# Batches of 424 nodes in place of 400 in a graph-network kernel, and a mask load placed four batches later

**Profiler page.** How to read it: one execution, slowest core, us unless ns; L and a number is a source line. 1 busy time by engine, 2 the same in 40 slices (tenths; PEclk the granted TensorE clock), 3 DMA queues, 4 the chain that set the end, 5 groups by cost and what they waited for, 6 DMA issues and landing times.

```text
span 3365.2 us, 74835 instructions
## 1 busy us (share of the span) xinstructions
PE 3062.3 (91%) x20161; PEld 2577.8 (77%) x20161; DVE 2405.2 (71%) x6311; ACT 1795.0 (53%) x3665; POOL 2014.8 (60%) x2013
## 2 busy tenths in 40 slices
PE   5665799999999999799999998999999899999998
PEld 4554577777777777688888887888888788888886
DVE  7000698888888888566666665666666589999998
ACT  1111477777777777344444443444444356666666
POOL 0000776555555540477777776777777677777775
PEclk6555799999999999899999999999999999999999
DMA  5554566655656554588878776777887778887776
GB/s 162 172 171 151 158 181 180 192 164 174 189 153 194 170 168 131 164 224 225 225 222 225 222 217 189 224 222 224 226 222 225 195 202 225 222 216 216 217 214 174
DMA packets 643913, 660.03 MB, mean 196 GB/s; under 512 B 65318, under 2 KB 543335, under 8 KB 643645
## 3 DMA queue, kind: packets, MB, share of 16 engines
q1 hardware_dynamic: 579034, 526.45, 52.1%
q0 software_dynamic: 64736, 132.11, 17.5%
HBM read 426.61 MB, written 231.68 MB: 196 GB/s over the span
## 4 chain that ended last, share of the span: by engine, by line
POOL 42%; PE 19%; issue 18%; SPq 9%; DMA 6%; DVE 4%; ACT 1%; POOLq 1%; DVEq 0%; ACTq 0%
POOL rows_b L1385 41%; SPq L453 6%; PE bank L995 3%; DMA resid_rows<-fres_b 3%; PE bank L1001 2%; PE bank L1005 2%; PE bank L1011 2%; PE bank L986 2%; PE bank L1026 2%; PE bank L975 2%; PE bank L980 2%; PE bank L976 2%; SPq L457 1%; PE bank L1022 1%; POOL frows_b L957 1%
## 5 line engine op out<-in xcount | busy, mean ns | idle before, releaser
L1385 POOL DMA_INDIRECT rows_b<-y_table,idx_b x1500 | 1468.0, 979 | 618.9 <-issue 448.1
L957 POOL DMA_INDIRECT frows_b<-hs_table,fidx_b x500 | 539.4, 1079 | 669.8 <-DVE fidx_b L1097 293.9
L1591 DVE TENSOR_TENSOR pre_b<-bank,rows_b 128x512 f32<-128x512 f32 x375 | 257.7, 687 | 331.2 <-issue 237.4
L1488 PE MATMUL bank<-z_b,to_slot 128*128 128x128 f32 x3000 | 411.9, 281 | 57.5 <-DVE pre_b L1591 56.5
L1480 PE MATMUL bank<-psi_dst_s,xt_b 128*128 128x128 f32 x3000 | 404.7, 279 | 32.7 <-DMA xt_b<-xT 15.3
L1488 PEld LDWEIGHTS bank<-z_b,to_slot 128*128 128x128 f32 x3000 | 367.2, 193 | 75.8 <-issue 65.1
L1585 DVE TENSOR_SCALAR to_node<-iota_row,dloc_c,invdeg_c 128x128 f32<-128x128 f32 x1500 | 422.6, 366 | 0.0
L1541 ACT COPY agg_b<-bank 128x400 f32<-128x400 f32 x375 | 181.8, 485 | 420.6 <-PE bank L1496 420.6
L1496 PE MATMUL bank<-to_node,m_b 128*128 128x128 f32 x3000 | 397.7, 276 | 3.4 <-ACT m_b L1549 3.4
L1480 PEld LDWEIGHTS bank<-psi_dst_s,xt_b 128*128 128x128 f32 x3000 | 371.9, 195 | 35.0 <-issue 29.2
L1549 ACT ACTIVATE m_b<-pre_b 128x512 f32<-128x512 f32 x375 | 235.2, 627 | 299.4 <-DVE pre_b L1591 297.8
(11 more groups left out here) (158 smaller groups left out, 5213.6 us busy)
## 6 DMA issues: line engine op xcount, KB each, us to landing
dl_b<-dloc_d SPq DMA_DIRECT2D x375, 256.0 KB
xt_b<-xT SPq DMA_DIRECT2D x375, 200.0 KB
xT<-xnew_b SPq DMA_DIRECT2D x250, 200.0 KB
y_table<-yrow_b SPq DMA_DIRECT2D x250, 200.0 KB
fdl_b<-dloc_d SPq DMA_DIRECT2D x125, 256.0 KB, 5.2
xt_in<-in_xT SPq DMA_DIRECT2D x100, 250.0 KB, 6.3
hs_table<-hs_out SPq DMA_DIRECT2D x100, 250.0 KB
fx_b<-in_xT SPq DMA_DIRECT2D x125, 200.0 KB, 5.8
```

Of the source, the lines that this page charges most:

```text
L957: nc.gpsimd.indirect_dma_start(frows_b[:, i.slot(AHEAD), k, :], None, hs_table, bass.IndirectOffsetOnAxis(ap=fidx_b[:, i.slot(AHEAD), k:k ...
L1385: nc.gpsimd.indirect_dma_start(rows_b[:, i.slot(UNROLL), k, :], None, table, bass.IndirectOffsetOnAxis(ap=idx_b[:, i.slot(UNROLL), k:k + 1 ...
L1488: last = nc.tensor.matmul(wide[1][:, b * D:(b + 1) * D], to_slot[:, j.slot(2), b * SLOTS:(b + 1) * SLOTS], z_b[:, j.slot(2), b * D:(b + 1) ...
L1591: v.tensor_tensor(pre_b[:, j.slot(2), :], wide[1][:, 0:K * D], rows_b[:, j.slot(UNROLL), :, :].rearrange("p k d -> p (k d)"), ALU.add).the ...
```

**Old kernel.**

- time before, median of 3 runs: 3385.04 us (3375.54 to 3391.53)
- the profiled execution's own time: 3367.01 us
- its span: 3365.2 us
- mean granted clock of TensorE: 0.937 of full speed
- PE busy: 3062.3 us (91%)
- PEld busy: 2577.8 us (77%)
- DVE busy: 2405.2 us (71%)
- POOL busy: 2014.8 us (60%)
- ACT busy: 1795.0 us (53%)
- chain that ended last, by engine: POOL 42%, PE 19%, issue 18%, SPq 9%, DMA 6%, DVE 4%

**Task.**

```python
def _L0_gnn_ref(x, edge_index, W_src, W_dst, attn, W_out, b_out, gamma, beta):
    ...
    h_src = (x @ W_src).reshape(N, H, D)
    h_dst = (x @ W_dst).reshape(N, H, D)
    h_src_e = h_src[src]
    e = jax.nn.leaky_relu(h_src_e + h_dst[dst], 0.2)
    s = jnp.einsum('ehd,hd->eh', e, attn)
    m = jax.ops.segment_max(s, dst, num_segments=N)
    exp = jnp.exp(s - m[dst])
    denom = jax.ops.segment_sum(exp, dst, num_segments=N)
    alpha = exp / (denom[dst] + 1e-08)
    msg = (h_src_e * alpha[..., None]).reshape(-1, H * D)
    out = jax.ops.segment_sum(msg, dst, num_segments=N)
    out = out @ W_out + b_out
    out = out + x
    ...
def _L1_gnn_ref(x, edge_index, psi_w, psi_b, phi_w, phi_b, dp_w, dp_b):
    ...
    for l in range(L):
        m = jax.nn.relu(jnp.concatenate([x[dst], x[src]], axis=-1) @ psi_w[l] + psi_b[l])
        agg = jax.ops.segment_sum(m, dst, num_segments=n) * inv_deg
        x = jax.nn.relu(jnp.concatenate([x, agg], axis=-1) @ phi_w[l] + phi_b[l]) + x
    return x @ dp_w + dp_b
x = _layernorm(x + _L0_gnn_ref(x, edge_index, ...), axis=-1)
x = _layernorm(x + _L1_gnn_ref(x, edge_index, ...), axis=-1)
```

**Change tried.** A batch has 424 nodes, so 118 batches cover the 50,000 nodes, padded to 50,032; every batch still has four edge tiles, whose windows begin at other nodes. The table stage takes 118 tiles of 424 nodes (4 x 106) in place of 100 of 500 (4 x 125). Rows in memory of the transposed arrays are 50,032 long. SyncE issues the mask load of a group of four batches in the turn four batches later, behind that turn's other loads, with the same wait for its buffer. VectorE leaves one turn of its loop to the unrolled tail. The general path keeps edge groups of 125, by a name of its own (`EP`); its lines are cut here but for two.

```diff
@@ -34,11 +34,12 @@
 HD = D // H
 SLOTS = 128
 K = 4
-BN = 400
-BATCHES = N // BN
+BN = 424
+BATCHES = -(-N // BN)
+NP = BATCHES * BN
 NBLK = BATCHES * K
 WIN = 128
-FROM = (0, 88, 184, 272)
+FROM = (0, 92, 204, 296)
 CT = 4
 CP = BN // CT
 BS = K * SLOTS
@@ -47,15 +48,16 @@
 Q = 4
 GROUPS = -(-BATCHES // Q)
 LANES = Q * K * H
-TP, TT = 125, 4
+TP, TT = BN // 4, 4
 TN = TP * TT
-TILES = N // TN
+TILES = NP // TN
 LAYERS = 3
 EPS = 1e-5
 BIG = 1e30
 GP = BATCHES
 GG = K
-EC = E // TP
+EP = 125
+EC = E // EP
 
 
 HEADS = 391
@@ -95,21 +97,21 @@
         return self.off % group == 0 and self.live()
 
 
-def walk(eng, body, count, lag, reach=2, pause=None, meanwhile=None, unroll=UNROLL):
+def walk(eng, body, count, lag, reach=2, pause=None, meanwhile=None, unroll=UNROLL, short=0):
 
 
 
     first = -(-(lag + reach) // unroll)
     for off in range(first * unroll):
         body(At(0, off, count, unroll))
-    turns = count // unroll
+    turns = count // unroll - short
     for start, end in ((first, turns),) if pause is None else ((first, pause), (pause, turns)):
         if start == pause:
             meanwhile()
         with eng.Fori(start, end) as turn:
             for off in range(unroll):
                 body(At(turn, off, count, unroll))
-    for off in range(count % unroll + lag):
+    for off in range(count - turns * unroll + lag):
         body(At(0, turns * unroll + off, count, unroll))
 
 
@@ -141,11 +143,11 @@
-        hs_table = dram("hs_table", [N, D])
-        attT = dram("attT", [D, N])
-        resid_rows = dram("resid_rows", [N, D])
-        xT_l = [dram(f"xT_{l}", [D, N]) for l in range(LAYERS)]
-        y_table = [dram(f"y_table_{l}", [N, D]) for l in range(LAYERS)]
+        hs_table = dram("hs_table", [NP, D])
+        attT = dram("attT", [D, NP])
+        resid_rows = dram("resid_rows", [NP, D])
+        xT_l = [dram(f"xT_{l}", [D, NP]) for l in range(LAYERS)]
+        y_table = [dram(f"y_table_{l}", [NP, D]) for l in range(LAYERS)]
         masks_d = dram("masks_d", [NBLK, 4, SLOTS])
         dloc_d = dram("dloc_d", [NBLK, SLOTS])
 
@@ -498,36 +500,36 @@
...
-        e_src = sb("e_src", [TP, 1], I32)
-        e_ints = sb("e_ints", [TP, 3], I32)
...
+        e_src = sb("e_src", [EP, 1], I32)
+        e_ints = sb("e_ints", [EP, 3], I32)
...
@@ -925,12 +927,13 @@
                     sp.dma_start(fdl_b[:, i.slot(4), :].unsqueeze(1),
                                  dloc_d[bass.ds(i.n(0, K), K), :].rearrange("k s -> (k s)").partition_broadcast(WIN)
                                  ).then_inc(h_dl_in[i.slot(4)], 16)
-                if i.opens(Q):
-                    s = i.slot(2 * Q) // Q
-                    held = min(Q, BATCHES - i.n()) * K if i.fixed else Q * K
-                    wait(sp, q_seg_sum, i.use(Q, -1))
+                late = i.back(4)
+                if late.opens(Q):
+                    s = late.slot(2 * Q) // Q
+                    held = min(Q, BATCHES - late.n()) * K if late.fixed else Q * K
+                    wait(sp, q_seg_sum, late.use(Q, -1))
                     sp.dma_start(fmask_b[0:held * H, s, :, :].rearrange("p m s -> p (m s)"),
-                                 masks_d[bass.ds(i.n(0, K), held), :, :].rearrange("k m s -> k (m s)").unsqueeze(1)
+                                 masks_d[bass.ds(late.n(0, K), held), :, :].rearrange("k m s -> k (m s)").unsqueeze(1)
                                  .broadcast_to([held, H, 4 * SLOTS])).then_inc(h_mask_in[s], 16)
                 b, d = i.back(15), i.back(17)
                 if b.live():
@@ -1179,7 +1182,7 @@
                     wait(dve, h_x1_out[b.slot(4)], b.use(4) * 16)
                     v.scalar_tensor_tensor(x1T_b[:, b.slot(4), :], c2_p[:, 0:BN], bias_c[:, 2:3], rs2_b[:], ALU.add, ALU.mult
                                            ).then_inc(h_x1, 1)
-            walk(dve, body, BATCHES, 13, reach=4, unroll=AHEAD)
+            walk(dve, body, BATCHES, 13, reach=4, unroll=AHEAD, short=1)
         give_back()
 
 
@@ -1608,7 +1611,7 @@
                         wait(dve, cols_out[q.slot(UNROLL)], (q.use(UNROLL) + ins[q.slot(UNROLL)]) * 16)
                     wait(dve, g_y, q.n(base + 1 - UNROLL) if not q.fixed or q.n() >= UNROLL else base)
                     v.tensor_tensor(xnew_b[:, q.slot(UNROLL), :], relu_b[:], xt_b[:, q.slot(UNROLL), :], ALU.add).then_inc(g_xnew, 1)
-            walk(dve, body, BATCHES, 6 if last_layer else 3, reach=UNROLL - 1)
+            walk(dve, body, BATCHES, 6 if last_layer else 3, reach=UNROLL - 1, short=1)
 
         with nc.Block() as block:
             @block.sync
@@ -1720,9 +1723,10 @@
     src[:E] = a["src"]
     dst[:E] = a["dst"]
     view = np.lib.stride_tricks.sliding_window_view
+    x = np.concatenate([a["x"], np.zeros([NP - N, D], np.float32)])
     psi, phi = a["L1_gnn_psi_w"], a["L1_gnn_phi_w"]
     arrays = {
-        "xT": a["x"].T, "x": a["x"],
+        "xT": x.T, "x": x,
         "dst_heads": dst[0:HEADS * SLOTS:SLOTS].reshape(1, HEADS), "dst_raw": view(dst, RAW)[0:HEADS * SLOTS:SLOTS],
         "edge_cuts": np.concatenate([view(src, CUT)[::GRAIN], view(dst, CUT)[::GRAIN]], axis=1),
         "src_flat": a["src"].reshape(E, 1),
@@ -1741,6 +1745,6 @@
         value = np.ascontiguousarray(value)
         given["in_" + name] = value
         args.append(nc.dram_tensor("in_" + name, value.shape, mybir.dt.from_np(value.dtype), kind="ExternalInput").ap())
-    args.append(nc.dram_tensor("out_x", [N, D], FP32, kind="ExternalOutput").ap())
+    args.append(nc.dram_tensor("out_x", [NP, D], FP32, kind="ExternalOutput").ap())
     gnn_kernel(nc, *args)
-    return run_bass_kernel_spmd(nc, [given], core_ids=[0]).results[0]["out_x"]
+    return run_bass_kernel_spmd(nc, [given], core_ids=[0]).results[0]["out_x"][:N]

```

More of the change, by code:

```diff
@@ L500, in gnn_kernel @@
         o_sh = sb("o_sh", [TP, 1, TT])
-        e_src = sb("e_src", [TP, 1], I32)
-        e_ints = sb("e_ints", [TP, 3], I32)
[L503 to L522, removed]
-        e_last = sb("e_last", [H, 1])
-        e_shift = sb("e_shift", [TP, H])
@@ L525, in gnn_kernel @@
[L525 to L530, removed]
+        e_src = sb("e_src", [EP, 1], I32)
+        e_ints = sb("e_ints", [EP, 3], I32)
+        e_row_i = sb("e_row_i", [EP, 2, EP], I32)
+        e_cols = sb("e_cols", [EP, 3])
+        e_row = sb("e_row", [EP, 2, EP])
+        e_more = sb("e_more", [EP, 1])
@@ new lines, in gnn_kernel @@
+        e_put_f = sb("e_put_f", [EP, 1])
+        e_put = sb("e_put", [EP, 1], I32)
+        is_last = sb("is_last", [EP, 1])
+        same = sb("same", [EP, EP])
+        carry_on = sb("carry_on", [EP, EP])
+        src_rows = sb("src_rows", [EP, D])
+        dst_rows = sb("dst_rows", [EP, D])
+        max_rows = sb("max_rows", [EP, H])
+        e_pre = sb("e_pre", [EP, D])
+        e_leaky = sb("e_leaky", [EP, D])
+        e_prod = sb("e_prod", [EP, D])
+        e_score = sb("e_score", [EP, H])
@@ L534, in gnn_kernel @@
+        e_keep = sb("e_keep", [H, EP])
+        e_pen = sb("e_pen", [H, EP])
+        e_sT = sb("e_sT", [H, EP])
+        e_run = sb("e_run", [H, EP])
+        e_last = sb("e_last", [H, 1])
+        e_shift = sb("e_shift", [EP, H])
+        e_max = sb("e_max", [EP, H])
+        e_terms = sb("e_terms", [EP, D + H])
+        e_total = sb("e_total", [EP, D + H])
+        e_den = sb("e_den", [EP, H])
+        e_inv = sb("e_inv", [EP, H])
+        e_out = sb("e_out", [EP, D])
         x_in = [sem(f"x_in{s}") for s in range(UNROLL)]
@@ L559, in gnn_kernel @@
         zero_out = sem("zero_out")
-        hd_table = dram("hd_table", [N, D])
-        max_table = dram("max_table", [N, H])
+        hd_table = dram("hd_table", [NP, D])
+        max_table = dram("max_table", [NP, H])
         score_d = dram("score_d", [E, H])
[L564 to L568, removed]
+        att_rows = dram("att_rows", [NP, D])
+        agrows_in = dram("agrows_in", [NP, D])
+        aggT_d = dram("aggT_d", [D, NP])
+        fin_rows = dram("fin_rows", [NP, D])
+        xT_last = dram("xT_last", [D, NP])
         def tile_rows(table, t):
@@ L690, in edge_sync @@
             with sp.Fori(0, EC) as t:
[L691 to L694, removed]
+                sp.dma_start(e_src[:], src_flat[bass.ds(t * EP, EP), :]).then_inc(e_loaded, 16)
+                sp.dma_start(e_ints[:, 0:1], dst_pad[bass.ds(t * EP + 1, EP), :]).then_inc(e_loaded, 16)
+                sp.dma_start(e_ints[:, 1:2], dst_pad[bass.ds(t * EP + 2, EP), :]).then_inc(e_loaded, 16)
+                sp.dma_start(e_ints[:, 2:3].unsqueeze(1), dst_pad[bass.ds(t * EP, 1), :].rearrange("a b -> (a b)").partition_broadcast(EP)).then_inc(e_loaded, 16)
                 for r in range(2):
-                    sp.dma_start(e_row_i[:, r, :].unsqueeze(1), dst_pad[bass.ds(t * TP + (1 - r), TP), :].rearrange("a b -> (a b)").partition_broadcast(TP)
+                    sp.dma_start(e_row_i[:, r, :].unsqueeze(1), dst_pad[bass.ds(t * EP + (1 - r), EP), :].rearrange("a b -> (a b)").partition_broadcast(EP)
```

(28 more changed lines are left out.)

**Forecast.** Most of the span was taken as paid per batch, GpSimd's gathers pacing the layers with TensorE close behind. Savings of 85 + 32 + 15 - 20 = 112 us gave 3273 us, between 3225 and 3325.

**After the run.** Run time went up by 60.7%.

The changed kernel takes 5442.42 us (median of 4 runs, 5440.45 to 5444.05) against 3385.98 us before: ratio 1.607, 95% interval 1.604 to 1.610. Its profiled execution has a span of 5440.0 us and a mean granted clock of 0.817.

A forecast was written before the change was run, and what follows sets the result against it.

The forecast's parts named there:

- Gathers set the layers' pace: Three layers: GpSimd's gathers pace each batch; 118 batches at 5.13 us against 125 at 5.07 save 85 us.
- 32 us from fewer batches: Attention stage, TensorE busy 534 of 560 us: 118 batches at 8.2 us against 125 at 8.0 save 32 us.
- 15 from the mask load: Attention stage: issuing the mask load later lets SyncE's stores through, credited with 15 us of TensorE's idle time.
- The table stage would lose 20 us: Table stage, paced by transfers: 118 smaller tiles at 2.7 us against 100 at 3.0, about 20 us more.
- The strongest way to slower: Layers: 1,696-byte pieces and 106-row stores move worse, transfers pace batches at 5.6 us, about 3440 us; chance of slower 0.07.

**Why the prediction was wrong, and what sets the time.**

I expected 3273 us, a gain of 112; the kernel takes 5442 us, a loss of 2056.

**The main cause** is how few DMA engines carry a transfer of 106 partition rows. Issuing the very same 106-row transfers as 96 and 10 rows takes the changed kernel from 5442 to 3121 us, and issuing the 100-row transfers of the kernel before as 94 and 6 rows, with batches of 400 kept, takes it from 3382 to 5119 us. With 96 and 4 rows it stays at 3362, with 93 and 7 it is 4199. This order follows from one rule: a transfer is spread over as many engines as the largest number up to 16 that divides its row count, which gives 16 for 96, 10 for 100, 5 for 125, 3 for 93, 2 for 94 and for 106. The Trainium skill, DMA: Bandwidth & Descriptors, section on why a DMA increments its semaphore by 16 and not by 1, states the rule ("100 partitions → 10; 127 partitions or a `[1, 1]` scalar → 1"). The runs here agree: the kernel of before with 16, 10, 3 and 2 engines by that rule takes 3362, 3382, 4199 and 5119 us. 127 rows were not tried.

The traces do not name the engine of a packet, but they hold the semaphore updates with which each transfer reports its end, and these show the engine counts more directly than the times do. A 106-row transfer makes 3 of them, a 125-row store 6, a 100-row transfer 11, a 128-row transfer 16. The pairs of 96 and 10, 96 and 4, 94 and 6, and 93 and 7 rows make 27, 21, 10 and 12 (in some traces up to 7% of the updates are missing). That is the rule's number for each transfer, plus one wherever it is under 16. In the table stage of the changed kernel the first of the three comes 7.8 us ahead of the other two, which lie 0.2 us apart; behind a 125-row store the first comes 5.0 us ahead of the other five, which lie within 0.8 us (medians). I read the early one as no engine's, and the late ones as one from each engine.

The size agrees too. If a row transfer is divided over its engines and all else over sixteen, the busiest engine has, per batch or tile (KB of 1,024 bytes, worked out from the shapes; first what it carries of the row transfers, then its sixteenth of the rest):

| | KB on the busiest engine | us, measured | GB/s |
|---|---|---|---|
| after, table stage | 106 + 13 | 5.5 | 22 |
| after, attention, steady turn | 212 + 62 | 12.4 | 23 |
| after, first layers | 106 + 58 | 7.4 | 23 |
| after, last layer | 212 + 45 | 11.8 | 22 |
| before with 94 and 6 rows, first layers | 96 + 57 | 6.9 | 23 |
| before with 94 and 6 rows, attention, steady turn | 192 + 61 | 11.3 | 23 |
| before with 94 and 6 rows, last layer | 192 + 45 | 11.1 | 22 |
| before with 93 and 7 rows, first layers | 64 + 57 | 5.7 | 22 |
| before with 93 and 7 rows, attention, steady turn | 128 + 61 | 8.8 | 22 |
| before with 93 and 7 rows, last layer | 128 + 45 | 8.8 | 20 |
| before, table stage (125 rows) | 50 + 16 | 3.0 | 22 |
| before, first layers (100 rows) | 20 + 57 | 5.05 | 16 |

Ten rows lie at 22 to 23 GB/s. The last row is well below that, since GpSimd's gathers set the pace there. The last layer with 93 and 7 rows is at 20, and why is not shown.

**Point by point.**
- Gathers set the layers' pace, so fewer batches save 85 us in the three layers. Right as a mechanism, hidden in the change by the slow stores: with the 106-row transfers issued as 96 and 10 rows the layers take 1888 us against 1976, 88 us less, and 112 less than the kernel of before with its own 100-row transfers in 96 and 4 rows (2000 us).
- In the attention stage, 32 us from fewer batches and 15 from the mask load. Single traces, one step at a time, bear both out. The stage takes 1049 us before, 1019 with the 100-row transfers in 96 and 4 rows, 985 with batches of 424 nodes and 106-row transfers in 96 and 10, and 967 with the mask load moved as well. So fewer batches are worth 34 us, the mask load 18, and 30 more come from splitting the transfers. The times of the last two kernels, 3136 and 3121 us, have overlapping intervals, so the 18 is not settled by time.
- The table stage would lose 20 us, with smaller tiles at 2.7 us. Wrong twice. It lost 367 us, at 5.5 us a tile; and with the stores in two parts it wins 80 against before, at 1.7 us a tile.
- The strongest way to slower was named: "row pieces of 1,696 bytes and 106-row stores move worse". Its second half is what happened, but I priced it at 5.6 us a layer batch and 3440 us in all, and gave slower 0.07. Measured were 7.4 and 11.8 us.

**The step that failed** is that the sum gave the 106-row transfers no price of their own. It took 5.13 us for a layer batch, 8.2 for an attention batch and 2.7 for a table tile, as if transfers kept up as before. Measured were 7.4 us in the first two layers and 11.8 in the last, 12.4 in a steady turn of the attention stage, and 5.5 a tile. What hid this cost is the use of the DMA share as the spare room of the transfers: the strongest way to slower was priced by it, "with a DMA share of 0.80 in the layers" and a pace of 5.6 us. The share is the mean of sixteen engines. It says nothing of a transfer on two, and after the change it reads 0.52 and 0.35 in layers whose pace the transfers set. I kept the row counts 100, 125 and 106 as sizes, where they had to be read as divisors. The trace of before held the hint: in the table stage, with a share of 0.58, the issues of `xt_in` behind the 125-row stores lasted 2.3 us at the median, those of `xt_b` behind the 100-row stores 0.36 us.

What stays open: whether two transfers on the same few engines, one after the other, cost more than their bytes, as the 20 GB/s of the last layer with 93 and 7 rows may mean; and how the 30 us that 96 and 4 rows gained in the attention stage arise, where the same trace shows the layers 24 us longer.

**What to carry to other kernels.**

Before a tile size is changed, factor the partition count of every transfer whose rows follow from it; where the largest divisor up to 16 is small, issue a multiple of 16 rows and a small rest (96 and 10 rows here, for under 0.4 us more of the queue). For 100 rows, whose divisor is 10, it brought nothing that is clear of noise (3362 us, one run, against 3382). The sign in a profile was a queue that is slow at a low mean DMA share, with issue instructions of several microseconds, each behind a transfer on few engines. The pace was the bytes of the busiest engine over 20 to 23 GB/s, and the mean share did not show it.

**What the runs showed of the hardware that was not expected.**

The table stage ran with TensorE at half its clock before, and nearly at full clock once its stores were in two parts, though TensorE was busy for about the same share. Three stretches of 40 us of the kernel before, from 0, 40 and 120 us (busy time and count of PE, PEld, DVE, ACT and POOL, then the granted clock as a share of full speed, the DMA share and GB/s):

```profile
...
0.00:40.00 40.00, 13.11 (x64) 11.60 (x64) 28.74 (x60) 5.38 (x8) 3.17 (x10) 0.87 0.54 143
40.00:80.00 40.00, 27.02 (x105) 23.06 (x105) 26.87 (x39) 7.61 (x13) 4.28 (x4) 0.50 0.61 181
...
120.00:160.00 40.00, 27.93 (x109) 24.12 (x110) 0.00 (x0) 7.61 (x13) 0.00 (x0) 0.50 0.57 172
```

and of the changed kernel with its stores in two parts:

```profile
...
0.00:40.00 40.00, 13.34 (x87) 11.93 (x88) 22.40 (x40) 7.14 (x11) 3.03 (x9) 1.00 0.61 161
40.00:80.00 40.00, 25.52 (x164) 20.81 (x162) 27.16 (x47) 11.88 (x21) 6.57 (x4) 0.91 0.89 237
...
120.00:160.00 40.00, 27.05 (x187) 22.65 (x186) 0.00 (x0) 13.48 (x23) 0.00 (x0) 0.96 0.93 251
```

In the kernel before the granted clock is 0.50 from 40 us to the end of the table stage, the lower of its two levels (1.2 GHz), with 105 to 109 matmul records in 40 us; with the stores split it is 0.91 and 0.96 in the two stretches shown, most of the time at the upper level (2.4 GHz), with 164 and 187 records. The pace of the stores and the clock changed together, and no run parts them, so how much of the step from 3.0 to 1.7 us a tile is the clock's is not shown. The mean DMA share in these two stretches is 0.89 and 0.93, at 237 and 251 GB/s.

A blocked queue also makes order dearer. The same wait ahead of a mask load, moved by four batches, is worth 18 us in the attention stage when stores are quick (985 to 967 us), and 101 us when they are slow (1653 to 1552 us), each from one trace of either kernel.
